# Work in another order in the prologues and steps of attention and gated stages, and unused TensorE products at the begins of stages

### What is the reference?

```python
def attention(x):                      # 16 heads of 16; layer 0: windowed, with x * sigmoid(sum |x|) for q
    q, k, v = split(x @ W_qkv)         # layers 0 and 2: rotary on q and k
    scores = q @ k.T / sqrt(16)        # layers 1 and 2: causal
    return softmax(scores) @ v @ W_proj + bias
def gated(x):                          # layer 0
    return (silu(x @ w_gate.T) * (x @ w_up.T)) @ w_down.T
x = x + attention(layer_norm(x)); x = x + feed_forward(layer_norm(x))
```

### Which lines change?

- `keep_busy` issues products of the identity with a block of constants into a PSUM bank that nothing reads; each is one 128x128 by 128x512 float32 matmul. It is called where TensorE's program is at the begin of a stage, at places in the prologues, and once in every second score tile of the quads' prologue.
- Window attention: GpSimd's two fills of p stand earlier, and batch 1's norm stands ahead of batch 0's bias.
- Quads: the v weights are split after the input, in both engines that split; the shuffle of the rotary part stands one step after the products that feed it, where it goes to the next batch; the split of the maxima stands first in its step.
- Gated: the input weights come in two transfers and are split in two parts around the input; TensorE waits for each part where it first reads it, and for the down weights ahead of the down products.

```diff
@@ -116,6 +116,12 @@
 
+def keep_busy(pe, PS, cst, bank, count):
+
+    for _ in range(count):
+        pe.matmul(PS[:, bank, :], cst[:, C_ID:C_ID + P], cst[:, 0:512], start=True, stop=True)
+
+
 def attention_window(nc, tag, X, cst, PS, scr, weights, rope, scale, dist, slopes, bias):
@@ -307,18 +313,18 @@
                 layer_norm_pool(pool, ln, 0, neg_half)
+                pool.memset(p[:, :, :, KW:S], 0.0).then_inc(tails_done, 1)
                 weigh(0)
...
                 lower(0, 0)
+                pool.wait_ge(tails_done, 1)
+                pool.memset(p[0:GLOB, :, 0, :], 1.0).then_inc(p_ready, 1)
                 rotated(0, 1)
...
                 lower(0, 2)
-                pool.memset(p[:, :, :, KW:S], 0.0).then_inc(tails_done, 1)
-                pool.wait_ge(tails_done, 1)
-                pool.memset(p[0:GLOB, :, 0, :], 1.0).then_inc(p_ready, 1)
+                layer_norm_pool(pool, ln, 1, neg_half)
                 add_bias(0)
-                layer_norm_pool(pool, ln, 1, neg_half)
                 add_bias(1)
@@ -675,6 +681,7 @@
                 pe.wait_ge(sin_done, NU)
+                keep_busy(pe, PS, cst, 6, 10)
                 for N in range(END):
@@ -774,6 +781,7 @@
                 plan[n] = ("project", 1, i)
+        swaps = {5: 0, 8: 1, 10: 2, 13: 3} if rope is not None else {}
         raised = {6: 0, 9: 1, 11: 2, 14: 3} if rope is not None else {}
@@ -959,6 +967,8 @@
                     kind, b, i = piece_at(N)
+                    if N % 8 == 4 and N // 8 + 1 < NB * NG:
+                        split_maxima(N // 8 + 1)
                     if kind == "turn":
@@ -969,8 +979,6 @@
                         layer_norm_pool(pool, ln, N // STEPS + 2, neg_half)
-                    if N % 8 == 4 and N // 8 + 1 < NB * NG:
-                        split_maxima(N // 8 + 1)
 
@@ -1011,6 +1019,9 @@
                     dve.tensor_tensor(comp[:, u % 2, 0, :], PS[:, bank, :], tabs[:, 0, :], ALU.mult).then_inc(cos_done, 1)
+
+                def exchange(b, u):
+
                     dve.wait_ge(sin_done, NU * b + u + 1)
@@ -1034,19 +1045,24 @@
                 layer_norm_dve(dve, ln, 0, source(0))
-                for i, w in enumerate((wqk_in, wv_in)):
+
+                def weights_low(i, w):
                     dve.wait_ge(w_high_done, i + 1)
...
                                       ALU.subtract).then_inc(w_low_done, 1)
+
+                weights_low(0, wqk_in)
                 for c in range(KC):
...
                                       ALU.subtract).then_inc(x_done, 1)
+                weights_low(1, wv_in)
                 if rope is not None:
...
                         rotate(0, u, (2 + u) % 4)
+                        exchange(0, u)
                 else:
@@ -1065,6 +1081,8 @@
                     piece(*piece_at(N))
+                    if N % STEPS in swaps and N // STEPS + 1 < NB:
+                        exchange(N // STEPS + 1, swaps[N % STEPS])
                     if N % STEPS == 24 and N // STEPS + 2 < NB:
@@ -1131,11 +1149,11 @@
                 act.activation(w_high[0][:, :, :].rearrange("p a b -> p (a b)"), wqk_in, ACT.Copy).then_inc(w_high_done, 1)
-                act.wait_ge(loaded_v, 16)
-                act.activation(w_high[1][:, :, :].rearrange("p a b -> p (a b)"), wv_in, ACT.Copy).then_inc(w_high_done, 1)
                 for c in range(KC):
...
                     act.activation(xnT[:, c, :], PS[:, c, :], ACT.Copy).then_inc(split_x, 1)
+                act.wait_ge(loaded_v, 16)
+                act.activation(w_high[1][:, :, :].rearrange("p a b -> p (a b)"), wv_in, ACT.Copy).then_inc(w_high_done, 1)
                 for u in range(NU):
@@ -1313,8 +1331,10 @@
 
+                keep_busy(pe, PS, cst, 5, 4)
                 for c in range(KC):
                     turn(0, c, c)
+                keep_busy(pe, PS, cst, 5, 2)
                 pe.wait_ge(w_low_done, 1)
@@ -1323,10 +1343,13 @@
                 values_of(0, 1, 7)
+                keep_busy(pe, PS, cst, 5, 9)
                 if causal:
...
                     scores(t)
+                    if t % 2:
+                        keep_busy(pe, PS, cst, 3, 1)
                 pe.wait_ge(va_done, 2)
@@ -1372,7 +1395,8 @@
         h_high, h_low = sb("h_high", [P, NHT, S], R32), sb("h_low", [P, NHT, S], R32)
-        loaded_i, loaded_d, preset = sem("loaded_i"), sem("loaded_d"), sem("preset")
+        loaded_i = [sem(f"loaded_i{c}") for c in range(KC)]
+        loaded_d, preset = sem("loaded_d"), sem("preset")
         w_high_done, w_low_done = sem("w_high_done"), sem("w_low_done")
@@ -1383,7 +1407,8 @@
             def _(sp):
-                sp.dma_start(wi[:, :, :].rearrange("p a b -> p (a b)"), w_in[:, :]).then_inc(loaded_i, 16)
+                for c in range(KC):
+                    sp.dma_start(wi[:, c, :], w_in[:, c * 2 * HID0:(c + 1) * 2 * HID0]).then_inc(loaded_i[c], 16)
                 sp.dma_start(wd[:, :], w_down[:, :]).then_inc(loaded_d, 16)
@@ -1436,11 +1461,15 @@
                 layer_norm_dve(dve, ln, 0, lambda t: X[:, t, :])
-                for c in range(KC):
+
+                def weights_low(c):
                     dve.wait_ge(w_high_done, c + 1)
...
                                       ALU.subtract).then_inc(w_low_done, 1)
+
+                weights_low(0)
                 input_low(0)
+                weights_low(1)
                 dve.wait_ge(w_high_done, KC + 1)
@@ -1470,10 +1499,13 @@
 
-                act.wait_ge(loaded_i, 16)
-                for c in range(KC):
+                def weights_high(c):
+                    act.wait_ge(loaded_i[c], 16)
                     act.activation(wi_high[:, c, :], wi[:, c, :], ACT.Copy).then_inc(w_high_done, 1)
+
+                weights_high(0)
                 input_high(0)
+                weights_high(1)
                 act.wait_ge(loaded_d, 16)
@@ -1499,6 +1531,8 @@
                             for c in range(KC):
+                                if n == 0 and part == 0:
+                                    pe.wait_ge(w_low_done, c + 1)
                                 out = PS[:, 2 + 2 * (n % 2) + part, :]
@@ -1506,6 +1540,7 @@
                         turn(b + 1)
+                    pe.wait_ge(w_low_done, KC + 1)
                     for t in range(TB):
@@ -1523,8 +1558,9 @@
 
+                keep_busy(pe, PS, cst, 5, 4)
                 turn(0)
-                pe.wait_ge(w_low_done, KC + 1)
+                keep_busy(pe, PS, cst, 5, 4)
                 with pe.Fori(0, NB - 1) as b:
@@ -2246,6 +2282,7 @@
                 pe.wait_ge(loaded_front, 64)
+                keep_busy(pe, PS, cst, 0, 4)
                 turn(0)
```

### What does the profiler show before the change?

The page is one execution under the profiler, slowest core; times in us unless marked ns, Lnnn a source line. Parts: engine busy times, 40 slices in busy tenths (PEclk is TensorE's granted clock), DMA queues, the critical chain, the costliest instruction groups (busy, mean ns, idle before and its releaser), DMA issues. The chain is left out here.

```text
span 2032.8 us, 29515 instructions
## 1 busy us (share of the span) xinstructions
PE 1631.1 (80%) x10710; PEld 1004.2 (49%) x10710; DVE 1186.2 (58%) x2606; ACT 977.1 (48%) x1547; POOL 470.7 (23%) x546
## 2 busy tenths in 40 slices
PE   3899999869968999921268899959996799988676
PEld 2455555558855555511245555546775344433433
DVE  2576767442345664659756665545444677775375
ACT  1677879632314544523024444536663366566321
POOL 4220210022323322020222321015664323210100
PEclk8799999979977999965559888978998699899598
DMA  6242240010044345010155325031112355140322
GB/s 212 52 100 53 63 94 1 1 63 0 0 139 120 93 115 146 2 48 0 54 130 146 104 59 130 1 118 47 48 48 70 98 145 142 36 114 1 112 84 84
DMA packets 66900, 156.14 MB, mean 77 GB/s; under 512 B 9853, under 2 KB 15366, under 8 KB 65994
## 3 DMA queue, kind: packets, MB, share of 16 engines
q1 hardware_dynamic: 66762, 154.32, 27.1%
HBM read 104.86 MB, written 51.52 MB: 77 GB/s over the span
## 5 line engine op out<-in xcount | busy, mean ns | idle before, releaser
L987 DVE TENSOR_REDUCE a_mx<-PS 128x1 f32<-128x512 f32 (+3 forms) x768 | 396.0, 553 | 199.8 <-PE PS L1219 124.3
L1160 ACT ACTIVATE a_pT<-PS 128x1024 f32<-128x1024 f32 (+3 forms) x384 | 308.7, 811 | 241.4 <-PE PS L1243 174.6
L1214 PE MATMUL PS<-a_k,a_q 64*128 64x512 f32 (+3 forms) x768 | 251.4, 452 | 68.4 <-DVE a_mx L987 39.0
L361 DVE CUSTOM_DVE_ANT_0 PS<-PS,a_dist 128x448 f32<-128x448 f32 x256 | 155.0, 648 | 72.0 <-PE PS L592 71.0
L1234 PE MATMUL PS<-a_q,a_k 64*128 64x512 f32 (+3 forms) x768 | 180.9, 451 | 11.3 <-DVE a_q L992 6.1
L1214 PEld LDWEIGHTS PS<-a_k,a_q 64*128 64x128 f32 x768 | 117.0, 204 | 128.0 <-DVE a_mx L987 93.2
L1257 PE MATMUL PS<-a_pT,a_va 128*32 128x512 f32 (+3 forms) x1536 | 173.0, 524 | 6.0 <-ACT a_raw L1118 6.0
L492 ACT ACTIVATE a_p<-PS,a_negm 128x448 f32<-128x448 f32 (+1 forms) x256 | 149.2, 640 | 3.4 <-DVE a_negm L361 1.9
L602 PE MATMUL PS<-cst,a_p 128*128 128x128 f32 x1024 | 143.1, 282 | 4.4 <-ACT a_pT L500 1.9
L1234 PEld LDWEIGHTS PS<-a_q,a_k 64*128 64x128 f32 x768 | 80.2, 193 | 117.0 <-issue 90.7
L602 PEld LDWEIGHTS PS<-cst,a_p 128*128 128x128 f32 x1024 | 110.9, 142 | 38.2 <-issue 32.7
(11 more groups left out here) (342 smaller groups left out, 3433.3 us busy)
## 6 DMA issues: line engine op xcount, KB each, us to landing
spread_scratch<-a_high SPq DMA_DIRECT2D x96, 256.0 KB, 6.5
a_q<-spread_scratch SPq DMA_DIRECT2D x96, 256.0 KB, 5.8
a_k<-spread_scratch SPq DMA_DIRECT2D x96, 256.0 KB, 6.6
f_gb<-gate_rows SPq DMA_DIRECT2D x68, 256.0 KB, 5.3
spread_scratch<-a_low SPq DMA_DIRECT2D x48, 256.0 KB, 7.4
window_scratch<-a_high SPq DMA_DIRECT2D x24, 256.0 KB, 2.3
a_q<-window_scratch SPq DMA_DIRECT2D x32, 192.0 KB, 5.9
a_k<-window_scratch SPq DMA_DIRECT2D x32, 192.0 KB, 6.3
```

What stands on the lines that cost most here:

```text
L361: dve.tensor_tensor_reduce(PS[:, bank, 0:KW], PS[:, bank, 0:KW], dt_[:, off:off + KW], float(slopes[2 * pair + a]), 3e38, ALU.add, ALU.min ...
L987: dve.tensor_reduce(mx[:, gg % 2, qt, 2 * half + a:2 * half + a + 1], PS[:, 4 + a, 0:kw], AX.X, ALU.max).then_inc(max_done, 1)
L1160: act.activation(pT[:, N // 2 % 2, N % 2, :, q0:S], PS[:, 2 * (N % 2):2 * (N % 2) + 2, q0:S], ACT.Exp, scale=SCALE).then_inc(exp_done, 1)
L1214: mm = pe.matmul(ps[:, 0:kw], q[rows, b % 2, pair, qt * P:(qt + 1) * P], k[rows, b % 2, pair, 0:kw], start=True, stop=not causal)
```

### How long did it take before?

| what | value |
|---|---|
| time, median of 3 runs | 2041.01 us (2038.54 to 2042.52) |
| profiled execution, time | 2034.73 us |
| its span | 2032.8 us |
| granted TensorE clock, mean | 0.878 |
| PE busy | 1631.1 us (80%) |
| PEld busy | 1004.2 us (49%) |
| DVE busy | 1186.2 us (58%) |
| ACT busy | 977.1 us (48%) |
| POOL busy | 470.7 us (23%) |

### Did it help?

Change in run time: -3.1%.

The changed kernel takes 1975.24 us (median of 4 runs, 1971.57 to 1984.31) beside 2040.71 us of the kernel before on the same chip (4 runs, 2038.54 to 2042.52). The ratio is 0.9686 with a 95% interval of 0.9651 to 0.9722: about 65 us less. The profiled execution of after was the slowest of its four (1984.31 us, span 1982.5), and that of before took 2034.73, so the two traces differ by 50 us, not by 65.

A forecast was written before the change was run, and what follows sets the result against it. It took TensorE at full clock to bound the long middles, and small waits, then TensorE at half clock, the stage begins. Terms of 12, 8.5, 20 and 2 us made 42.5 us: 1999 us, range 1975 to 2024.

The forecast's parts named there:

- the earlier split of the maxima and the last stage's clock together: Quad stages' split of the maxima made earlier, and the clock in the last stage: 2 us for both.
- Window attention, forecast 12 us: Start of window attention: 7 us from an earlier second-batch rstd and minima, 5 us from a held clock until 70 us.
- Gated stage, forecast 8.5 us: Start of the gated stage: 6.5 us from a first product near 418.5 instead of 425.05, 2 us from full clock.
- The quads' prologues, forecast 20 us by a held clock: Starts of three quad stages, some 30 us at clock 0.50: 8 us in each of two, 4 in the rotary one.
- The unused products: Window attention: ten take roughly 4.3 us at full clock and fit into TensorE's 9.38 us wait.
- The way to the other side: Unused products don't raise the clock, cost 0.86 us each, some 12 us a quad stage: 2052 us; chance of slower 0.04.

### Why was the prediction right or wrong?

The measured outcome is 65 us less (2040.71 to 1975.24), and the range of 1975 to 2024 us held it by a quarter of a microsecond. That it was inside is luck: terms for the begins of stages that were too large made up for a far larger one, in the steps, that was nearly left out, and the 42.5 us of the sum are two thirds of what was measured.

The main cause is the order of two small pieces in the steps of the quad stages: GpSimd's split of the maxima first in its step, and VectorE's rotary shuffle one step later. With these two alone the kernel before took 2000.27 us, a ratio of 0.9817 (0.9751 to 0.9882), some 37 us less. In the rotary stage, 24.5 us shorter in the trace, the waits of TensorE get shorter (at one place 0.50 us instead of 1.31), and its clock falls less often: over the forty steps in which the next batches are projected, it is busy 83.9 us with both orders changed and 98.4 with the split alone moved, for the same products. That is 14.5 of the 22.4 us between the two there; the other 7.9 are idle time. That the clock makes the greater part was shown by putting one unused product of 256 columns at twelve of these waits, with the shuffle in its old place: the stage fell from 338.7 to 322.8 us at more work for TensorE.

Point by point:

- The prediction gave 2 us to the earlier split of the maxima and the last stage's clock together, and nothing to the shuffle. This is the step that failed: it looked for lost clock only at the begins of stages, and took the long middles to be held by TensorE at full clock. In the kernel before, two stretches of 50 us from the middles of the causal and rotary quads (length; busy us and count of PE, PEld, DVE, ACT, POOL; granted clock) have 0.93 and 0.76:

```profile
773.90:823.90 50.00, 46.72 (x468) 29.24 (x466) 28.32 (x58) 23.38 (x35) 7.76 (x14) 0.93 0.52 132
1196.10:1246.10 50.00, 44.08 (x339) 25.71 (x335) 27.16 (x58) 19.07 (x28) 16.28 (x18) 0.76 0.37 106
```

  The split alone brought 7.2 us in the causal quads and 4.1 in the scrambled ones, and with the shuffle 24.5 in the rotary ones.
- Window attention, forecast 12 us: 7 for GpSimd making the second batch's rstd earlier, behind which VectorE's minima over the first scores wait, and 5 for the clock. The minima came 5.9 us earlier in the stage and the stage was 4.2 us shorter in the profile; without the unused products it was 3.6 shorter. The earlier start was sized about right, but not all of it reached the stage's time; the clock's 5 us came to nothing. The products did hold 0.97 in the 8 us from 43.2 us on (0.51 at that place without them), but with 0.81 and 0.61 in the next two stretches of 8 us the clock was no better than without them (0.64 and 0.79), since TensorE waited there, 3.44 us at one place.
- Gated stage, forecast 8.5 us, 6.5 for a first product that no longer waits for the down weights and 2 for its start at full clock: 4.7 in the profile, and 5.3 without unused products. The first product came 7.1 us earlier in the stage (forecast 6.5), but a wait of 1.21 us for the second part of the split weights followed, and the products ran at half clock (0.63 us instead of 0.40) to 422.4 all the same.
- The quads' prologues, forecast 20 us by a held clock: the products did hold it, at a mean of 1.00 instead of 0.64 in the prologue of the causal quads, which got 1.6 us shorter. So TensorE's clock bound little there; the stretches that the forecast rested on already had 41 products in 5 us at 0.50 and 42 at 1.00. Whether VectorE's reductions or the fetched groups bind instead, no run separates. Where TensorE is busy without a gap, in the first steps of the causal quads, the clock stood at 0.50 with the products too (from 611.9 us on, 5.00 of 5 us busy). The clock didn't carry on into the steps either: they took 241.2 us with the products and 241.4 without.
- The unused products were also sized at half. One was taken for 0.43 us at full clock; four took 3.67 us, 0.92 us each, as a float32 product of 512 columns is two instructions.
- The way to the other side, products that cost more than they give: added alone to the kernel before they made no difference clear of noise (ratio 0.9992, 0.9962 to 1.0023). It did happen in the latent stage, which is 3.1 us longer, since its four products stand behind a wait for loads and delay the turn by 4.5 us.

What stays open: of the 65 us of the whole, the two orders in the steps have 37 and the unused products some 7 by the ratios, which is not clear of noise. The new order in the prologues of window attention, the gated stage and the quads has the rest: 20 us by the ratios with it (0.9719) and without it (0.9817), but 11.6 by the window and gated stages of the two traces. The intervals are too wide to say which.

### What carries over to other kernels?

Read the granted clock in the steady steps too, in stretches as long as a few steps: where it is below 1.00 and TensorE is busy, look for a short wait just ahead of the slow place. Small work of another engine (a shuffle of 0.7 us, a split of 0.7 us behind a sum of 1.3) belongs behind what TensorE waits for next, and such waits are best removed together: here either order alone gave 0.9 or 4.2 us in the rotary stage, and both 24.5. Unused products paid here inside such waits (15.9 us for twelve); in a prologue where TensorE did not set the pace they held the clock and gained 1.6 us, and behind a late load they cost 4.5.

### What did the runs show of the hardware that was not expected?

- The clock fell after a wait of 1.31 us in a stretch where TensorE was busy 10.1 of 12.8 us, and stayed at 1.00 where the same wait was 0.50 us. The length of the wait is not all: a wait of 1.63 us for the same split input was followed by products at half clock in one batch (0.74 us) and at full clock in the next (0.47 us). The effects don't add: 0.9 and 4.2 us alone, 24.5 together.
- In the causal quads after the change, TensorE was busy 5.00 of 5 us at a granted clock of 0.50 (from 611.9 us on), and had 1.00 only later (from 626.9 us on, 4.84 of 5 us busy).
- A float32 product of 128x128 by 128x512 took 0.92 us at full clock (3.67 us for four) and, behind an idle time of 6.30 us, 1.44 us at a mean granted clock of 0.64 (5.77 us for four).
